# Latent attention on one core: the maxima's way from a column to a row, and the order of a step's blocks

## The chip, the cores and the metric

One Trainium2 chip, one of its cores. The metric is the time of one execution on the device in microseconds. The kernel computes two transformer layers in one launch; the change touches one phase of the second.

## The reference, cut to what matters

The input is 8 batches of 512 tokens of 128 numbers. The phase in question is the second layer's attention, 16 heads of 8 numbers, whose keys and values come from a latent of 32:

```python
def _L1_attn_ref(x, Wq, bq, Wl, bl, Wk, bk, Wv, bv, Wo, bo):
    q = (x @ Wq + bq).reshape(B, S, H, Dh)
    latent = x @ Wl + bl
    k = (latent @ Wk + bk).reshape(B, S, H, Dh)
    v = (latent @ Wv + bv).reshape(B, S, H, Dh)
    scores = jnp.einsum('bihd,bjhd->bhij', q, k) * SCALE
    attn = jax.nn.softmax(scores, axis=-1)
    out = jnp.einsum('bhij,bjhd->bihd', attn, v).reshape(B, S, D)
    out = out @ Wo + bo
    return out
```

Around it: x = x + attention 0 (with positions taken from the scores) + experts 0 (2 of 8); then, on a layer norm of that, x = x + this attention + experts 1 (4 of 32, and shared ones).

## The kernel before

`two_layers` runs the phases one behind another: norm, the first attention, its experts, norm with the latent's projections (`latent_programs`), `latent_attention_phase`, experts. Each phase is a block with one program for each engine: PE (TensorE), DVE (VectorE), ACT (ScalarE), POOL (GpSimd) and SP, which only issues DMAs. Engines wait for one another by semaphores that count up; those of this phase start at 1, hence the many "+ 1".

**Units and groups.** A unit m is one head of one batch: 8 x 16 = 128 units. Four units u = 0 to 3 make a group `it`, of which there are 32. For a group, `q_parts[:, r, u, :]` and `k_parts[:, r, :]` (r is `it` modulo 2) hold q and k as stacked rows: 96 rows of high and low parts of the numbers, and row `MAX` = 96, where k has ones and q has the negated maximum of each query's scores. So a product over all rows gives the score less its maximum. SP loads a group by 15 DMAs (L1727: 3 pieces of k; L1732: 12 pieces of q, 8 partitions each) once the group two before it is used up (L1724).

**The two score products.** `scores` (L1858) makes, for one of four blocks of 128 queries, the scores by 512 keys in `scores_ps`; DVE reduces them to the negated maximum of each query, a column of 128 partitions (L1779). `scores_by_keys` (L1875) makes, for one of four blocks of 128 keys, the scores by 512 queries less the maxima, in `turned_ps`; ACT takes the exponential of it into `probsT` (L1822). It needs the maxima as a row along queries. Both PSUM tiles have two halves, so a block c waits for the reduction, or the exponential, of block c - 2 of the same stream.

**The maxima's way.** `turn_maxima` (L1861) turns the four columns of a unit by four fp32 matmuls with the identity into one row of `max_ps`, and ACT copies that row to row `MAX` of `q_parts` (`max_row`, L1826). PE waits for it ahead of the unit's first `scores_by_keys` (L1872).

**The rest of a unit.** `weigh` (L1888) multiplies half of the probabilities of a pair of heads by their values, four matmuls into four bands of `out_ps`; a ones column gives the sums. A group further: ACT copies `out_ps` out (`keep_out`), PE spreads the sums over the rows (`sums`, L1895), DVE takes four reciprocals, one behind each of four reductions of a unit (`invert`, L1789), POOL multiplies (`normalise`, L1749), and PE multiplies by Wo (`output`, L1905, with a row of biases once in four groups, L1903). POOL also scatters a tile of tokens for the experts once a unit (L1752) and copies values for `weigh` (`own_values`, L1743).

**The order.** Each engine's program goes through the same steps, one for each unit n = 4 it + u (`all_steps`). PE's step is: for c = 0 to 3, `scores_by_keys` of unit n and `scores` of unit n + 2, block c; behind c = 0 `turn_maxima` of unit n + 1; in even steps behind c = 1 and c = 3 a half weighing of units n - 2 and n - 1; after the step `sums` (u = 2) or `output` (u = 1). DVE reduces unit n + 2 in step n, with the reciprocals between in u = 3; ACT does the exponentials of unit n and the row of unit n + 1. The queues run in the order written.

## Time and profile before

| | us |
|---|---|
| median of 3 runs | 3335.2 |
| lowest and highest | 3331.54, 3335.5 |
| the profiled execution | 3330.7 |
| its span | 3329.0 |

The profile shows one execution. "Busy" is the time in which an engine had an instruction under way; an instruction's idle time before it is put down to whoever released it last. PE's matmuls overlap, so their starts tell more than their lengths. PEld is the loading of weights, beside PE. SPq rows are the issues of DMAs on SP's queue; the DMA itself lands later. PEclk is the share of full clock that was granted to PE.

### The profile page before, as it was taken

What the parts mean: (1) busy time and instruction counts of PE and PEld (TensorE: products, weight loads), DVE (VectorE), ACT (ScalarE), POOL (GpSimd) and SP (SyncE); (2) the same over time, 40 slices, a digit from 0 to 9 for tenths busy, and PEclk for the clock granted to TensorE, in tenths of its full rate; (3) what the DMA queues carried; (4) which work ended last, traced back from release to release, by engine and by line L of the source; (5) the groups of instructions that cost most, each with busy time, mean ns of one, the idle gap of its engine ahead of it and who ended that gap; (6) DMA issues with size and microseconds to landing.
All of it is one profiled execution on the core that took longest, in us unless ns stands there. A gap on an engine that the chain in (4) does not pass through costs nothing. (4 is left out here: it accounts for less than half of the span.)

```text
span 3329.0 us, 50341 instructions
## 1 busy us (share of the span) xinstructions
PE 2756.3 (83%) x13411; PEld 1640.6 (49%) x13412; DVE 2585.6 (78%) x3168; ACT 2044.0 (61%) x4073; POOL 1461.7 (44%) x1329
## 2 busy tenths in 40 slices
PE   4688888888888888888888669945999999998998
PEld 3354544454544545454545456632444444445984
DVE  5899999999999999999999535666566656664546
ACT  2588888888888888888888624413555555553321
POOL 2455555555555555555555300442222222221176
PEclk9899899989899999999998789957999999999999
DMA  6000000000000000000000031243011101111552
GB/s 244 18 25 23 23 23 24 24 24 24 24 24 24 24 24 24 24 24 24 24 24 23 14 111 49 78 116 110 25 32 30 30 27 32 30 28 52 157 163 69
DMA packets 195749, 156.93 MB, mean 47 GB/s; under 512 B 27484, under 2 KB 169554, under 8 KB 194258
## 3 DMA queue, kind: packets, MB, share of 16 engines
q1 hardware_dynamic: 183378, 130.78, 12.7%
q0 software_dynamic: 12288, 25.19, 2.7%
q8 instruction: 34, 0.56, 0.1%
q14 instruction: 49, 0.40, 0.0%
HBM read 80.37 MB, written 58.72 MB: 42 GB/s over the span
## 5 line engine op out<-in xcount | busy, mean ns | idle before, releaser
L1153 DVE COPY_PREDICATED cw_table_ps<-cw_masks,cw_table_ps 128x1024 f32<-128x1024 int16 (+5 forms) x384 | 540.7, 1408 | 51.3 <-DVE cw_table_ps L1153 1.7
L1353 PE MATMUL cw_scores_ps<-cw_kT,cw_qT 128*128 128x512 f32 x1024 | 553.3, 668 | 24.6 <-ACT cw_kT L1220 16.9
L1779 DVE TENSOR_REDUCE la_neg_max<-la_scores_ps 128x1 f32<-128x512 f32 x512 | 339.1, 679 | 271.1 <-PE la_scores_ps L1858 268.8
L1822 ACT ACTIVATE la_probsT<-la_turned_ps 128x512 f32<-128x512 f32 x512 | 294.4, 598 | 325.8 <-PE la_turned_ps L1875 324.2
L1372 PE MATMUL cw_turn_ps<-ident,cw_probs 128*128 128x128 f32 x2048 | 319.0, 306 | 180.8 <-ACT cw_probs L1280 113.3
L1234 ACT COPY cw_logits<-cw_scores_ps 128x1024 f32<-128x1024 f32 x256 | 258.9, 1011 | 294.2 <-PE cw_scores_ps L1353 294.2
L1372 PEld LDWEIGHTS cw_turn_ps<-ident,cw_probs 128*128 128x128 f32 x2048 | 254.7, 156 | 321.1 <-issue 161.7
L1280 ACT ACTIVATE cw_probs<-cw_logits,cw_neg_max 128x512 f32<-128x512 f32 x512 | 364.1, 727 | 12.4 <-DVE cw_neg_max L1160 9.2
L1060 POOL CAST cw_shift_f<-cw_shift 128x1280 bf16<-128x1280 int16 x64 | 80.0, 1250 | 588.8 <-DVE cw_masks L1137 588.8
L1353 PEld LDWEIGHTS cw_scores_ps<-cw_kT,cw_qT 128*128 128x128 f32 x1024 | 200.3, 216 | 188.8 <-issue 154.3
L1160 DVE TENSOR_REDUCE cw_neg_max<-cw_logits 128x4 f32<-128x2048 f32 x128 | 290.4, 2269 | 0.0
L1228 ACT COPY cw_probsT<-cw_turn_ps 128x512 f32<-128x512 f32 x512 | 274.8, 593 | 3.5 <-PE cw_turn_ps L1372 3.4
L1875 PE MATMUL la_turned_ps<-la_q_parts,la_k_parts 128*128 128x512 f32 x512 | 256.7, 502 | 14.3 <-ACT la_probsT L1822 14.3
L1384 PE MATMUL cw_out_ps<-cw_probsT,cw_v 128*64 128x512 f32 x1024 | 251.1, 611 | 5.3 <-ACT cw_probsT L1228 5.3
L1858 PE MATMUL la_scores_ps<-la_k_parts,la_q_parts 96*128 96x512 f32 x512 | 218.3, 428 | 13.1 <-DMA la_q_parts<-latent_q 11.7
L1083 POOL TENSOR_TENSOR cw_frac<-cw_frac,cw_slope 128x1280 f32<-128x1280 f32 x64 | 185.6, 2899 | 89.2 <-ACT cw_slope L1262 89.2
L1124 DVE TENSOR_TENSOR_SCAN cw_lead<-cw_g_sig,cw_cap 128x1368 f32<-128x1368 f32 x64 | 192.0, 3001 | 26.4 <-ACT cw_g_sig L1246 26.4
L1171 DVE TENSOR_TENSOR_SCAN cw_table_ps<-cw_keep,cw_table_ps 128x1368 f32<-128x1368 bf16 x64 | 192.7, 3011 | 2.2
L1088 POOL TENSOR_TENSOR cw_logits<-cw_logits,cw_frac 128x1280 f32<-128x1280 f32 x64 | 185.5, 2898 | 13.4 <-POOL cw_frac L1083 13.4
L1875 PEld LDWEIGHTS la_turned_ps<-la_q_parts,la_k_parts 128*128 128x128 f32 x512 | 98.5, 193 | 183.8 <-ACT la_probsT L1822 108.9
L1078 POOL TENSOR_TENSOR attn_out<-cw_y,attn_out 128x512 f32 (+1 forms) x128 | 163.0, 1273 | 56.8 <-ACT cw_y L1270 37.9
L2544 POOL DMA_INDIRECT ex_got<-expert_y,plan_slots x128 | 123.1, 962 | 144.2 <-DMA expert_y<-ex_y_out 105.4
(244 smaller groups left out, 5573.3 us busy)
## 6 DMA issues: line engine op xcount, KB each, us to landing
cw_x_batch<-xn_T SPq DMA_DIRECT2D x64, 256.0 KB, 2.4
expert_x<-attn_out SPq DMA_DIRECT2D x6, 2048.0 KB, 30.3
ex_x_in<-expert_x SPq DMA_DIRECT2D x48, 256.0 KB, 3.2
expert_y<-ex_y_out SPq DMA_DIRECT2D x48, 256.0 KB, 2.2
cw_wout<-Wout_dram SPq DMA_DIRECT2D x256, 32.0 KB
la_k_parts<-latent_k SPq DMA_DIRECT2D x96, 64.0 KB
la_q_parts<-latent_q SPq DMA_DIRECT2D x384, 16.0 KB
expert_x<-attn_out SPq DMA_DIRECT2D x5, 1024.0 KB, 10.6
```

What stands on the lines that cost most here:

```text
L1153: dve.copy_predicated(rows[:, :, far + 1:H1][:, :, ::-1], masks[:, i, :, far + 1:H1][:, :, ::-1], rows[:, :, 1:H1 - far][:, :, ::-1]).then ...
L1160: dve.tensor_reduce(neg_max[:, h], logits[:, k, h * TB:(h + 1) * TB], AX.X, ALU.max, negate=True).then_inc(max_ready, 1)
L1228: act.copy(probsT[:, c, :], turn_ps[:, c % 2, :]).then_inc(probs_ready, 1)
L1234: act.copy(logits[:, k, b:R:TB, :], scores_ps[:]).then_inc(logits_ready, 1)
L1280: act.activation(probs[:, h, b].rearrange("p c k -> p (c k)"), logits[:, k, h * TB + b, :], ACT.Exp, bias=neg_max[:, h, b:b + 1], accum_ou ...
L1353: op = pe.matmul(scores_ps[:, h, :], qT[:, k, b * P:(b + 1) * P], kT[:, h], start=True, stop=True)
L1372: op = pe.transpose(turn_ps[:, c % 2, b * P:(b + 1) * P], probs[:, h, b, c], core.ident[:])
L1384: pe.matmul(out_ps[half, :], v[:, c, h * DH:(h + 1) * DH], probsT[:, c, :], start=(c < 2), stop=(c >= TB - 2)).then_inc(out_done, 1)
L1779: dve.tensor_reduce(neg_max[:, s, b:b + 1], scores_ps[:, b % 2, :], AX.X, ALU.max, negate=True).then_inc(max_done, 1)
L1822: act.activation(probsT[:, u, c, :], turned_ps[:, c % 2, :], ACT.Exp).then_inc(exp_done, 1)
L1858: pe.matmul(scores_ps[:, c % 2, :], q_parts[0:MAX, r, u, c * P:(c + 1) * P], k_parts[0:MAX, r, :], start=True, stop=True).then_inc(scores_ ...
L1875: pe.matmul(turned_ps[:, c % 2, :], k_parts[:, r, c * P:(c + 1) * P], q_parts[:, r, u, :], start=True, stop=True).then_inc(turned, 1)
```

## The change

`turn_maxima`, `max_ps`, `max_row` and their semaphores go. `neg_max` gets a place for each of the four units of a group. SP issues, for each unit, four DMAs (`load_maxima`): each, once DVE has reduced block b, takes that column of 128 words to its 128 places in row `MAX` of `q_parts`. PE waits for the four of a unit ahead of its first `scores_by_keys`, and DVE for those of the unit four back before it reduces into the same place. On SP's queue a group's load now stands between the maxima of its predecessor's units 1 and 2. PE's step has one half weighing behind c = 1 in every step, and `sums` or `output` behind c = 2. ACT's copy of `out_ps` comes behind the fourth exponential of its unit, no longer ahead of it.

```diff
--- before.py
+++ after.py
@@ -1460,7 +1460,7 @@
         self.bo_row = sb("bo_row", [1, TB, P])
         self.sum_rows = sb("sum_rows", [P, P])
         self.counted = {n: nc.alloc_semaphore(name="la_" + n) for n in (
-            "zeroed", "parts0", "parts1", "vh_ready", "scores_done", "max_done", "max_turned", "max_rows", "turned", "exp_done",
+            "zeroed", "parts0", "parts1", "vh_ready", "scores_done", "max_done", "max_rows0", "max_rows1", "max_rows2", "max_rows3", "turned", "exp_done",
             "weighed", "out_kept", "sum_done", "inv_ready", "aT_ready", "y_done", "y_added")}
 
 
@@ -1668,7 +1668,7 @@
 
         v, wo, vh, k_parts = la.v, la.wo, la.vh, la.k_parts
         q_parts = sb("q_parts", [P, 2, HG, S], F32R)
-        neg_max = sb("neg_max", [P, 2, TB])
+        neg_max = sb("neg_max", [P, HG, TB], F32R)
         probsT = sb("probsT", [P, HG, TB, S])
         out_sb = sb("out", [P, S])
         inverse = sb("inverse", [P, S])
@@ -1676,7 +1676,6 @@
 
         scores_ps = ps("scores_ps", [P, 2, S])
         turned_ps = ps("turned_ps", [P, 2, S])
-        max_ps = ps("max_ps", [P, S])
         sums_ps = ps("sums_ps", [P, S])
         y_ps = ps("y_ps", [P, S])
         out_ps = ps("out_ps", [P, S])
@@ -1687,7 +1686,7 @@
         MAX = 3 * F
         zeroed = sem("zeroed")
         vh_ready, scores_done, max_done = sem("vh_ready"), sem("scores_done"), sem("max_done")
-        max_turned, max_rows = sem("max_turned"), sem("max_rows")
+        max_rows = [sem(f"max_rows{u}") for u in range(HG)]
         turned, exp_done, weighed = sem("turned"), sem("exp_done"), sem("weighed")
         out_kept, sum_done, inv_ready, aT_ready = sem("out_kept"), sem("sum_done"), sem("inv_ready"), sem("aT_ready")
         y_done, y_added = sem("y_done"), sem("y_added")
@@ -1717,7 +1716,9 @@
             @block.sync
             def _(sp):
                 q_words, k_words = q_parts.bitcast(F32), k_parts.bitcast(F32)
-                for it in range(ITS):
+                maxima_words = neg_max.bitcast(F32)
+
+                def load_group(it):
                     b, g, r = it // GROUPS, it % GROUPS, it % 2
                     sp.wait_ge(zeroed, 2 * min(it, 1) + 3)
                     if it >= 2:
@@ -1731,6 +1732,20 @@
                             at = t * F + u * DH
                             sp.dma_start(q_words[at:at + DH, r, u, :], la.q_rows[b, part, head]).then_inc(parts_loaded[r], 16)
 
+                def load_maxima(m):
+                    r, u = m // HG % 2, m % HG
+                    for b in range(TB):
+                        sp.wait_ge(max_done, TB * m + b + 2)
+                        sp.dma_start(q_words[MAX:MAX + 1, r, u, b * P:(b + 1) * P], maxima_words[:, u, b:b + 1],
+                                     allow_slow_non_contiguous=True).then_inc(max_rows[u], 16)
+
+                load_group(0)
+                load_group(1)
+                for m in range(UNITS):
+                    if m % HG == 2 and 2 <= m // HG + 1 < ITS:
+                        load_group(m // HG + 1)
+                    load_maxima(m)
+
             @block.gpsimd
             def _(pool):
                 def own_values(m, u):
@@ -1772,11 +1787,12 @@
 
             @block.vector
             def _(dve):
-                def maxima(m, u, between=None):
-                    s = u % 2
+                def maxima(m, it, u, between=None):
+                    if exists(m - HG):
+                        dve.wait_ge(max_rows[u], 16 * TB * it + 1)
                     for b in range(TB):
                         dve.wait_ge(scores_done, TB * m + b + 2)
-                        dve.tensor_reduce(neg_max[:, s, b:b + 1], scores_ps[:, b % 2, :], AX.X, ALU.max,
+                        dve.tensor_reduce(neg_max[:, u, b:b + 1], scores_ps[:, b % 2, :], AX.X, ALU.max,
                                           negate=True).then_inc(max_done, 1)
                         if between is not None:
                             between(b)
@@ -1798,7 +1814,7 @@
                     n = it * HG + u
                     between = (lambda i: invert(it - 1, i)) if u == 3 and group(it - 1) else None
                     if exists(n + 2):
-                        maxima(n + 2, (u + 2) % HG, between)
+                        maxima(n + 2, it if u < 2 else it + 1, (u + 2) % HG, between)
                     elif between is not None:
                         for i in range(TB):
                             between(i)
@@ -1821,10 +1837,6 @@
                             act.wait_ge(weighed, 2 * TB * (pair - 1) + 1)
                         act.activation(probsT[:, u, c, :], turned_ps[:, c % 2, :], ACT.Exp).then_inc(exp_done, 1)
 
-                def max_row(m, r, u):
-                    act.wait_ge(max_turned, m + 2)
-                    act.copy(q_parts[MAX:MAX + 1, r, u, :], max_ps[0:1, :]).then_inc(max_rows, 1)
-
                 def keep_out(it):
                     act.wait_ge(weighed, TB * HG * (it + 1) + 1)
                     act.wait_ge(sum_done, it + 1)
@@ -1835,15 +1847,9 @@
                     it = b * GROUPS + g
                     n = it * HG + u
                     if exists(n):
-                        exponentials(n, b, g, u, (0, 1))
-                    if exists(n + 1):
-                        max_row(n + 1, g % 2 if u < HG - 1 else 1 - g % 2, (u + 1) % HG)
-                    if exists(n):
-                        exponentials(n, b, g, u, (2,))
+                        exponentials(n, b, g, u, range(TB))
                     if u == 1 and group(it - 1):
                         keep_out(it - 1)
-                    if exists(n):
-                        exponentials(n, b, g, u, (3,))
 
                 all_steps(act, step)
 
@@ -1858,18 +1864,10 @@
                     pe.matmul(scores_ps[:, c % 2, :], q_parts[0:MAX, r, u, c * P:(c + 1) * P], k_parts[0:MAX, r, :],
                               start=True, stop=True).then_inc(scores_done, 1)
 
-                def turn_maxima(m, u):
-                    pe.wait_ge(max_done, TB * (m + 1) + 1)
-                    pe.wait_ge(max_rows, m + 1)
-                    for b in range(TB):
-                        op = pe.matmul(max_ps[0:1, b * P:(b + 1) * P], neg_max[:, u % 2, b:b + 1], core.ident[:],
-                                       start=True, stop=True)
-                    op.then_inc(max_turned, 1)
-
-                def scores_by_keys(m, g, u, c):
+                def scores_by_keys(m, b, g, u, c):
                     r = g % 2
                     if c == 0:
-                        pe.wait_ge(max_rows, m + 2)
+                        pe.wait_ge(max_rows[u], 16 * TB * (b * GROUPS + g + 1) + 1)
                     if c >= 2 or exists(m - 1):
                         pe.wait_ge(exp_done, TB * m + c)
                     pe.matmul(turned_ps[:, c % 2, :], k_parts[:, r, c * P:(c + 1) * P], q_parts[:, r, u, :],
@@ -1910,20 +1908,19 @@
                     it = b * GROUPS + g
                     n = it * HG + u
                     ahead = (b, g, u + 2) if u < 2 else (b, g + 1, u - 2) if g < GROUPS - 1 else (b + 1, 0, u - 2)
-                    last = (it, u - 2) if u >= 2 else (it - 1, u + 2)
+                    half = u % 2
+                    last = (it, 0) if u >= 2 else (it - 1, 2)
                     for c in range(TB):
                         if exists(n):
-                            scores_by_keys(n, g, u, c)
+                            scores_by_keys(n, b, g, u, c)
                         if exists(n + 2):
                             scores(n + 2, *ahead, c)
-                        if u % 2 == 0 and c % 2 == 1 and exists(n - 2):
-                            weigh(n - 2, *last, c // 2)
-                        if c == 0 and exists(n + 1):
-                            turn_maxima(n + 1, (u + 1) % HG)
-                    if u == 2 and group(it - 1):
-                        sums(it - 1)
-                    if u == 1 and group(it - 2):
-                        output(*((b, g - 2) if g >= 2 else (b - 1, g + 2)))
+                        if c == 1 and exists(n - 2 - half):
+                            weigh(n - 2 - half, *last, half)
+                        if c == 2 and u == 2 and group(it - 1):
+                            sums(it - 1)
+                        if c == 2 and u == 1 and group(it - 2):
+                            output(*((b, g - 2) if g >= 2 else (b - 1, g + 2)))
 
                 all_steps(pe, step)
```

## Rows read from the trace of the kernel before

**Rows 1.** The page's first part: each engine's busy us, share, instructions.

```profile
PE 2756.3 (83%) x13411; PEld 1640.6 (49%) x13412; DVE 2585.6 (78%) x3168; ACT 2044.0 (61%) x4073; POOL 1461.7 (44%) x1329
```

**Rows 2.** Windows view, latent attention; the last columns are PEclk, DMA share, GB/s.

```profile
2336.00:3046.00 710.00, 661.96 (x3372) 310.16 (x3371) 438.93 (x637) 376.80 (x668) 189.60 (x281) 0.97 0.10 29
```

**Rows 3.** Windows view, two whole groups from k0 of u3 to the next.

```profile
2433.55:2454.80 21.25, 19.92 (x108) 9.58 (x107) 14.38 (x21) 11.85 (x21) 6.05 (x9) 1.00 0.12 32
2410.73:2433.55 22.82, 21.51 (x109) 10.01 (x107) 13.78 (x20) 11.86 (x21) 6.04 (x9) 0.93 0.10 30
```

**Rows 4.** Timeline (start us, length us, engine line op), plain steps of PE.

```profile
2442.42 0.50 PE L1875 MATMUL la_turned_ps<-la_q_parts,la_k_parts 128*128 128x512 f32 x1
...
2442.75 0.40 PE L1858 MATMUL la_scores_ps<-la_k_parts,la_q_parts 96*128 96x512 f32 x1
...
2442.99 0.40 PE L1875 MATMUL la_turned_ps<-la_q_parts,la_k_parts 128*128 128x512 f32 x1
...
2443.56 1.06 PE L1888 MATMUL la_out_ps<-la_probsT,la_vh 128*32 128x512 f32 x8
...
2444.55 0.50 PE L1875 MATMUL la_turned_ps<-la_q_parts,la_k_parts 128*128 128x512 f32 x1
...
2448.03 1.05 PE L1905 MATMUL la_y_ps<-la_wo,la_aT 128*128 128x128 f32 x8
...
2448.84 0.48 PE L1875 MATMUL la_turned_ps<-la_q_parts,la_k_parts 128*128 128x512 f32 x1
```

**Rows 5.** Timeline of u3 and u0: DVE, SP's queue, PE behind them.

```profile
2434.18 0.39 PE L1858 MATMUL la_scores_ps<-la_k_parts,la_q_parts 96*128 96x512 f32 x1
...
2434.61 0.69 DVE L1779 TENSOR_REDUCE la_neg_max<-la_scores_ps 128x1 f32<-128x512 f32 x1 [1.70 <-PE la_scores_ps L1858]
...
2436.24 0.69 DVE L1779 TENSOR_REDUCE la_neg_max<-la_scores_ps 128x1 f32<-128x512 f32 x1
...
2437.23 1.23 SPq L1727 DMA_DIRECT2D la_k_parts<-latent_k  x3
...
2438.50 4.05 SPq L1732 DMA_DIRECT2D la_q_parts<-latent_q  x12
...
2439.80 1.03 PE L1865 MATMUL la_max_ps<-ident,la_neg_max 128*1 128x128 f32 x8 [0.91 <-DVE la_neg_max L1779]
2440.51 0.63 DVE L1779 TENSOR_REDUCE la_neg_max<-la_scores_ps 128x1 f32<-128x512 f32 x1
...
2440.76 0.50 PE L1875 MATMUL la_turned_ps<-la_q_parts,la_k_parts 128*128 128x512 f32 x1
```

**Rows 6.** Groups by line, 2318:3046: busy us, mean ns, idle before <-releaser.

```profile
L1875 PE MATMUL la_turned_ps<-la_q_parts,la_k_parts 128*128 128x512 f32 x512 | 256.7, 502 | 14.3 <-ACT la_probsT L1822 14.3
...
L1865 PE MATMUL la_max_ps<-ident,la_neg_max 128*1 128x128 f32 x1024 | 138.4, 280 | 27.3 <-DVE la_neg_max L1779 27.2
...
L1826 ACT CAST la_q_parts<-la_max_ps 1x512 fp32r<-1x512 f32 x128 | 73.3, 573 | 20.9 <-PE la_max_ps L1865 17.8
```

**Rows 7.** Small DMAs: timelines, issues (last number: us to landing), packets.

```profile
2205.71 1.82 SPq L1503 DMA_DIRECT2D lat_bq_col<-bq_dram  x4
...
2319.87 1.65 SPq L1732 DMA_DIRECT2D la_q_parts<-latent_q  x5
...
2322.91 1.22 PE L1858 MATMUL la_scores_ps<-la_k_parts,la_q_parts 96*128 96x512 f32 x2 [11.68 <-DMA la_q_parts<-latent_q]
...
router_rhs<-centroidT_dram SPq DMA_DIRECT2D x1, 4.0 KB, 1.6
...
bias_cols<-b_cols_dram SPq DMA_DIRECT2D x1, 12.0 KB, 2.9
router_rhs<-router_wT_dram SPq DMA_DIRECT2D x1, 16.0 KB, 2.1
...
q1 hardware_dynamic: 2240, 0.09, 33.7%
```

**Rows 8.** Windows view, the low stretch of the clock in the slower group.

```profile
2418.00:2421.40 3.40, 3.40 (x12) 1.09 (x12) 1.02 (x2) 1.17 (x2) 2.14 (x2) 0.50 0.23 59
```

## What the change should do to the time

> **What bounds the kernel now.** I read the page's busy shares first [rows 1]: PE leads. Only the latent attention is touched. Its first score stands at 2322.91 us [rows 7], and in the stretch that I take for it, to 3046, PE is busy for 662 of 710 us, DVE for 439, ACT for 377 [rows 2]. A busy PE is not PE at its peak, so next I read one group (four units, u0 to u3) in order of time. I write k0 to k3 for the matmuls into turned_ps (L1875), s0 to s3 for those into scores_ps (L1858). The stretch 2433.55 to 2454.80 runs from the k0 of one u3 to the next: 21.25 us [rows 3]. The group ahead of it takes 22.82 with a low clock in it. 32 x 21.25 is 680 us; some 13 groups of the second kind (below) and the bias row of y, once in four groups, make up the phase's 710.
>
> What PE does costs by starts, not by durations [rows 4]: k to s 0.33 us, s to the next k 0.24, so a pair that follows a pair costs 0.57; a block of plain fp32 behind a pair adds the last 0.1 of it and itself: a half weighing 1.0 (2443.56 to 2444.55), four turned maxima 0.96 (2439.80 to 2440.76 [rows 5]), an output 0.8 (2448.03 to 2448.84). Sums are a block of like size, 0.9. Where does PE wait? Twice, both in u3 and u0. DVE has a reciprocal between the maxima there: its reductions start at 2434.61, 2436.24 and, three further on, 2440.51, a pitch of 1.63 and then 1.42 us, where a plain reduction takes 0.69 [rows 5], and the turning at 2439.80 stood 0.91 us idle for the last of them. The waits view sums that wait to 27.2 us, and that of k for ACT to 14.3 [rows 6]. So the phase is bound by PE's own queue, with DVE as the limit across u3 and u0.
>
> **Removed.** turn_maxima: 1024 matmul records, 138.4 us busy [rows 6]; on PE's queue 0.96 us in each of the four steps, 3.85 us of the 21.25. The copy of the row on ACT (L1826, 128 x 0.57 us [rows 6]) goes too; ACT is busy 377 of 710, so I cost it at nothing, except that it stands ahead of exponentials: k's whole wait for ACT, 14.3 us or 0.4 a group [rows 6], I let go with it.
>
> **Moved.** One half weighing a step, not two in u0 and u2; sums and output go from a step's end to behind its third pair. The same instructions, no more blocks than before: nothing in sum. All that they wait for is older than before: weigh reads probabilities complete one step ago. Behind the later weighing stand ACT's reuse of probsT (needed at the next even step, weighed at c = 1 of the step before), and POOL's own_values with the scatter behind it, up to 2.1 us later; POOL is busy 190 of 710 us [rows 2], its scatters' landing hidden in a step of 4 to 5 us; cost nothing, and one step's slack is left. keep_out moves behind u1's last exponential (in the frame below it ends at 12.1 + 1.15 + 0.6 = 13.85) and the weighing of u2 needs it at 13.9. Cost nothing; if that cover is gone, 0.6 us a group, the copy's own length.
>
> The sum for PE without any wait: 21.25 - 3.85 - 0.91 - 0.40 is 16.1. DVE doesn't allow that, so I lay out the new order, 0 being the k0 of u3. u3: s0 0.33, k1 0.57, s1 0.81, weigh 1.14, k2 2.14, s2 2.47, k3 2.71; DVE's reductions end at 1.43, 3.06, 4.47, 5.87 by the pitches above (DVE starts 0.43 behind s, 2434.18 to 2434.61 [rows 5]); s3 needs the second: 3.12. u0: k0 3.4, s0 needs the third, 4.5; s1 the fourth, 5.9; weigh 6.25, k2 7.25, s3 8.06. u1: k0 8.4, weigh 9.6, k2 10.6, output 11.3, k3 12.1, k0 of u2 due at 12.7. u2 then takes 4.3 by the same steps. A group is 17.0 us, if no row of maxima comes late: 4.25 less.
>
> **Added: the DMAs.** 512 on SP's queue, each a column of 128 words into one row, and no row of the trace shows one. Issue: the nearest are the column loads lat_bq_col, 0.42 us each with 0.04 between them, 0.47 a piece [rows 7]; four are 1.87 us a unit. From issue to use: the last piece of the first group was issued at about 2321.2 (five from 2319.87, 0.34 apart) and its first score started at 2322.91, 1.7 us later; router_rhs landed after 1.6 and 2.1 [rows 7]. Bounds: 1.6 below; above, the second bias_cols load, 2.9 us [rows 7]. I take 1.7: it is the row of the same queue, the same tile and the same waiting engine, from issue to use. How long the packets take to drain: the two bias_cols loads' stretch of 4.1 us (1892.9 to 1897) has 2240 packets at 33.7% of 16 engines' time [rows 7], which is 9.9 ns each; spread over 16 engines 128 cost 0.08 us, on one engine 1.3 us.
>
> Who waits? k0 of each unit. The last maximum of u0 (reduced at 0.75) is issued at 0.8 and usable at 2.5; k0 of u0 comes at 3.4. That of u1 (5.87) is usable at 7.7; needed at 8.4. That of u3 is safe by 2 us. The one of u2 isn't: SP issues load_group of the next group just ahead of it, 3 k pieces and 12 q pieces, 1.23 + 0.04 + 4.05 = 5.3 us [rows 5], and that can't start before the maxima of u1 are issued, 6.35. Today it starts freely at the end of u3's k3. So SP is free at 11.7, the four columns of u2 (ready since 9.25) go out at 11.7, 12.2, 12.6, 13.1, and k0 of u2 starts at 13.1 + 1.7 = 14.8 in place of 12.7: 2.1 us of new wait in each group, with PE's whole queue behind it, the scores of the next group included. The group is 19.1 us, 2.15 less than now; in 31 groups 67 us.
>
> **The clock.** The granted clock is 0.97 over 710 us [rows 2], so 43 us stood at half speed (1.2 for 2.4 GHz), some 13 stretches of 3.4 us each [rows 8]. The one shown follows the sparse part of u3 and u0, PE with pairs and waits alone; a group with one is 1.57 us longer [rows 3]. The new order keeps that sparse part (2.7 to 6.2) and adds a second one, 12.1 to 15.9, around the new wait. I take twice as many stretches: 13 more, 20 us. Bounds: none more (0), and one for each sparse part, 64 in all (51 more, 80 us).
>
> **Forecast.** 67 - 20 = 47 us less. The profiled execution took 3330.7 us (span 3329.0 and 1.7 around it), 4.5 under the median of 3335.2; the difference is taken off the median: 3288.
>
> **Against the change, a rule.** The pitch and the landing above are rows of other shapes, and 128 separate packets are what the change asks for. The Trainium skill, DMA: Bandwidth & Descriptors, section Rules for kernel authors, warns against turning data by "a plain DMA with a rearranged access pattern (19× difference)" and says that a last dimension with gaps goes as one descriptor an element. Its section on why a DMA increments its semaphore by 16 gives the engines as the largest count up to 16 that divides the slowest dimension of both sides; by that a column of 128 uses 16, if the row is carried as 128 elements, and 1 if it isn't. No run here shows which; the first is what the forecast rests on, the second is rival A, both priced by rows.
>
> **Rivals.**
> A. The columns drain on one engine (or into one partition in turn), 1.28 us each. Then u2's four leave from 11.7 on and are usable at 11.7 + 1.7 + 4 x 1.28 = 18.5: 5.8 us of wait; u0's four, the first ready at -1.15, at 5.7 against 3.4: 2.3; u1's last at 8.9 against 8.4: 0.5. The group is 17.0 + 8.6 = 25.6, 4.35 more than now: 31 x 4.35 is 135, some 3470. For it: no row shows this shape. Against: in rows 7 no column load took long. The point from which slower is reached, for a mere latency x over 1.7: x + (x - 0.9) + (x - 0.7) = 2.15, x = 1.25, so 2.95 us from issue to use, just above bias_cols' 2.9. Chance of A or a latency over 2.95: 0.2.
> B. The wait of u2 is the same, but the clock falls in both sparse parts of each group: 64 stretches, 67 - 80 = 13 us slower at worst; with 47 of them, 14 us faster. 3321 to 3348, about no change. For it: two sparse parts; against: only 13 of 32 groups fall now with the same part. Chance 0.12.
> C. No row comes late (load pieces issue faster, or the columns pass them): 17.0 a group, 132 us less, 3203 to 3225 with the clock. The SP order in the diff speaks against it. Chance 0.06.
>
> **Chances and range.** The forecast's own case, 3265 to 3315 (issue to use 1.6 to 2.4 us, stretches 13 to 39), has 0.62. With C below and A and B above, 3240 to 3385 leaves C's 0.06 and the greater part of A's tail out, about 0.2. A measurement of this kernel tells some 0.2% (7 us) from no change. Faster 0.73 (forecast, C, part of B), same 0.05, slower 0.22.
>
> **What would show it.** Right: no L1865 and L1826; in the waits view k (L1875) waiting for a DMA into la_q_parts some 31 times, 2 us each; SP's queue with four column issues of about 0.42 behind each load_group; groups of 19.1, clean ones; u3 and u0 paced by DVE. Wrong: such waits at u0, u1 and u3 (latency or drain, A); L1875 with no DMA wait (C); a granted clock under 0.93 in the phase (B); issues of more than 0.5 us, or a landing over 2.9 us. Outside the phase nothing should move.

## Result and the profile after

| | before | after |
|---|---|---|
| median of the runs | 3335.2 us | 3312.7 us (3312.0 to 3314.4) |
| ratio to before, 95% interval | | 0.9936 (0.9918 to 0.9953) |
| profiled execution / its span | 3330.7 / 3329.0 us | 3312.0 / 3310.3 us |
| first load of the phase to the experts' first load | 733.5 us | 710.7 us |
| mean group, k0 of u3 to the next (31 groups) | 22.18 us | 21.62 us |

The change makes the kernel 22.6 us faster, 0.64%. The forecast was 47 us: direction and range held, the size was over twice too large.

The page of after, first part and clock slices (shares of the span; tenths of full clock in 40 slices):

```profile
PE 2671.2 (81%) x12387; PEld 1591.1 (48%) x12388; DVE 2577.3 (78%) x3168; ACT 1974.3 (60%) x3945; POOL 1461.7 (44%) x1329
...
PEclk9899998999998999999999779967888898988999
```

PE has 1024 matmuls fewer than in [rows 1] and 85 us less busy time, ACT 70 less. PE alone lost over four times what the span lost. The windows view of the same phase (us, busy us of PE, PEld, DVE, ACT, POOL, then granted clock, DMA share, GB/s), to set beside [rows 2] and [rows 3]:

```profile
2336.00:3026.00 690.00, 577.36 (x2368) 262.71 (x2367) 431.10 (x637) 306.33 (x541) 189.61 (x281) 0.88 0.16 30
2340.00:2880.00 540.00, 452.70 (x1850) 205.79 (x1849) 338.17 (x501) 240.49 (x425) 149.15 (x224) 0.88 0.17 31
2714.05:2734.42 20.37, 17.14 (x78) 7.64 (x77) 14.04 (x21) 9.56 (x18) 6.05 (x9) 1.00 0.18 33
```

The granted clock of the phase fell from 0.97 to 0.88 (1.2 GHz for 2.4 in a quarter of it). The third line is the only whole group at full clock but the phase's last, and it has the bias row of y in it; in two kernels below (e3, e6) whose full-clock groups are the same but for work inside the wait, a group without that row takes 19.80 us, against 21.25 in [rows 3]. PE is idle for 3.2 of its 20.4 us, against 1.3 of 21.25. For what? Lines of the phase (busy us, mean ns, idle before and its releaser) and its waits (us in total, times, longest):

```profile
L1873 PE MATMUL la_turned_ps<-la_q_parts,la_k_parts 128*128 128x512 f32 x512 | 265.2, 519 | 77.1 <-DMA la_q_parts<-la_neg_max 75.4 <-ACT la_probsT L1838 0.7
L1864 PE MATMUL la_scores_ps<-la_k_parts,la_q_parts 96*128 96x512 f32 x512 | 240.7, 472 | 45.2 <-DVE la_neg_max L1795 32.9 <-DMA la_q_parts<-latent_q 12.0 <-ACT la_probsT L1838 0.2
...
PE la_turned_ps L1873 <- DMA la_q_parts<-la_neg_max: 73.6, 26, 4.7
```

L1865 and L1826 of [rows 6] are gone, and with them 27 of PE's idle and 14 of the wait for ACT. In their place k waits 75 us for the maxima's DMA, 73.5 of it in 25 waits at k0 of u2 and 1.8 at the phase's very first k; the mean matmul is longer at both lines for the low clock (519 against 502 ns at L1873). The tile view of la_q_parts has the new DMA itself (issue in ns, min/median/max):

```profile
L1739 SPq DMA_DIRECT2D la_q_parts<-la_neg_max x512: 468/513/1194, 2328.9 to 3010.2; - x171
...
DMA to landing us min/median/max: 1.9/1.9/3.1
```

And the timeline of one group, u1 to u2, shows the wait and what follows it (start us, length us, engine, line):

```profile
2610.52 1.47 SPq L1728 DMA_DIRECT2D la_k_parts<-latent_k  x3
...
2612.03 4.04 SPq L1733 DMA_DIRECT2D la_q_parts<-latent_q  x12
...
2613.95 1.07 PE L1886 MATMUL la_out_ps<-la_probsT,la_vh 128*32 128x512 f32 x8
...
2616.11 2.41 SPq L1739 DMA_DIRECT2D la_q_parts<-la_neg_max  x4
...
2616.67 0.40 PE L1864 MATMUL la_scores_ps<-la_k_parts,la_q_parts 96*128 96x512 f32 x1
...
2619.98 0.79 PE L1873 MATMUL la_turned_ps<-la_q_parts,la_k_parts 128*128 128x512 f32 x1 [2.91 <-DMA la_q_parts<-la_neg_max]
2620.57 0.63 PE L1864 MATMUL la_scores_ps<-la_k_parts,la_q_parts 96*128 96x512 f32 x1
...
2621.98 1.94 PE L1886 MATMUL la_out_ps<-la_probsT,la_vh 128*32 128x512 f32 x8
```

SP issues 15 load pieces ahead of the four columns of u2, as forecast; PE stands 2.91 us at k0 of u2. Then k takes 0.79, not 0.50, and the half weighing 1.94, not 1.07: u2, the unit that nothing holds up, runs at half speed right behind the idle stretch, as its granted clock (0.50) says.

```profile
2619.62:2626.45 6.83, 6.47 (x17) 2.86 (x17) 2.08 (x3) 1.79 (x3) 0.00 (x0) 0.50 0.10 10
```

**The books of the 18.7 us of span.** A full-clock group is 1.45 us shorter: 31 x 1.45 = 45 less. Low clock: in the order-alone kernel below, whose groups have none, mean minus full-clock group is 21.50 - 21.25 = 0.25 (the bias row, less what the short first and last groups save); before has 22.18 - 21.25 - 0.25 = 0.68 for the clock, after 21.62 - 19.80 - 0.25 = 1.57: 31 x 0.89 = 28 more. The first and last units outside these 31 groups give 5.5 (22.9 for the phase less the 17.4 of the groups). The norm ahead ends 2.0 us later and the experts behind take 2.2 more, neither touched by the diff. 45 - 28 + 5.5 - 4.2 is 18, against 18.7. The 28 are a low figure: the 0.25 isn't the same in both, since the bias row adds 1.25 us to a group of before (22.50 for 21.25) and 0.57 to one of after (20.37 for 19.80), and after's last group is short (16.29). Taken group by group (each one's time over its full-clock length, bias row apart) the clock costs some 21 us in before and 56 in after, 35 more, and the bias rows and the last group give 7 back.

### The profile page after: what moved, and what is told of

The parts are those of the page before. It is cut to its first block and busy times, and to the rows that moved or that the text cites. A ratio compares the mean times of both kernels' runs of the same rounds, so it can differ in the third digit from the quotient of the medians.

```text
span 3310.3 us, 48393 instructions
## 1 busy us (share of the span) xinstructions
PE 2671.2 (81%) x12387; PEld 1591.1 (48%) x12388; DVE 2577.3 (78%) x3168; ACT 1974.3 (60%) x3945; POOL 1461.7 (44%) x1329
## 5 line engine op out<-in xcount | busy, mean ns | idle before, releaser
L1795 DVE TENSOR_REDUCE la_neg_max<-la_scores_ps 128x1 fp32r<-128x512 f32 x512 | 334.2, 674 | 258.8 <-PE la_scores_ps L1864 257.7
L1873 PE MATMUL la_turned_ps<-la_q_parts,la_k_parts 128*128 128x512 f32 x512 | 265.2, 519 | 77.1 <-DMA la_q_parts<-la_neg_max 75.4
L1864 PE MATMUL la_scores_ps<-la_k_parts,la_q_parts 96*128 96x512 f32 x512 | 240.7, 472 | 45.2 <-DVE la_neg_max L1795 32.9
L1873 PEld LDWEIGHTS la_turned_ps<-la_q_parts,la_k_parts 128*128 128x128 f32 x512 | 106.7, 209 | 272.9 <-ACT la_probsT L1838 100.6
L1758 POOL COPY la_vh<-la_v 128x32 f32<-128x32 f32 x128 | 26.7, 209 | 441.5 <-PE la_out_ps L1886 335.8
```

Of the source, the lines that this page charges most:

```text
L1795: dve.tensor_reduce(neg_max[:, u, b:b + 1], scores_ps[:, b % 2, :], AX.X, ALU.max, negate=True).then_inc(max_done, 1)
L1864: pe.matmul(scores_ps[:, c % 2, :], q_parts[0:MAX, r, u, c * P:(c + 1) * P], k_parts[0:MAX, r, :], start=True, stop=True).then_inc(scores_ ...
L1873: pe.matmul(turned_ps[:, c % 2, :], k_parts[:, r, c * P:(c + 1) * P], q_parts[:, r, u, :], start=True, stop=True).then_inc(turned, 1)
```

## The experiments

The kernels below ran in three sets, each together with the kernel before, on chips where the median of before was 3331.8 (e1, e3, e4, e5), 3334.8 (e6 to e9) and 3334.5 (e10 to e12); "gain" is against that median, and gains are what is compared below. "Low" is the time at half clock from the first k to the last, added up over the phase, with the number of stretches, but without the 3 to 5 us of a stretch that is under way at the first k in every kernel; a "full-clock group" has neither low clock nor bias row.

| kernel | median us | ratio to before (95%) | gain us | full-clock group | mean group | low us (stretches) |
|---|---|---|---|---|---|---|
| before | 3335.2 |  |  | 21.25 | 22.18 | 48 (13) |
| after | 3312.7 | 0.9936 (.9918 to .9953) | 22.6 | 19.80 | 21.62 | 157 (29) |
| e4, order alone | 3312.4 | 0.9938 (.9922 to .9955) | 19.4 | 21.25 | 21.50 | 0 |
| e5, DMA alone | 3308.6 | 0.9924 (.9908 to .9941) | 23.3 | 20.85 | 21.63 | 154 (29) |
| e3, both fills | 3268.9 | 0.9809 (.9793 to .9826) | 62.9 | 19.80 | 20.31 | 20 (6) |
| e6, fill in the wait | 3268.5 | 0.9796 (.9780 to .9812) | 66.3 | 19.80 | 20.26 | 38 (10) |
| e7, fill in the sparse part | 3321.8 | 0.9956 (.9939 to .9972) | 13.0 |  | 22.00 | 150 (29) |
| e10, e5 with fill in the wait | 3312.5 | 0.9941 (.9924 to .9957) | 22.1 | 20.87 | 21.62 | 130 (27) |
| e12, loads behind u2's columns | 3354.4 | 1.0070 (1.0052 to 1.0089) | -19.9 | 21.2 | 22.93 | 181 (31) |
| e1, loads among the columns | 3231.2 | 0.9700 (.9684 to .9716) | 100.6 | 18.42 | 19.03 | 44 (12) |
| e8, e1 with fills | 3228.5 | 0.9678 (.9662 to .9694) | 106.3 | 18.42 | 18.92 | 3 (1) |
| e9, e1 with six loads on ACT | 3187.1 | 0.9556 (.9540 to .9572) | 147.7 | 16.93 | 17.56 | 14 (4) |
| e11, e9 in the old order | 3252.6 | 0.9754 (.9738 to .9770) | 81.9 | 17.63 | 19.65 | 133 (24) |

**The two parts apart.** e4 is the kernel before with only PE's and ACT's new order (cut: `output` and ACT's copy move as in the change):

```diff
...
-                        if u % 2 == 0 and c % 2 == 1 and exists(n - 2):
-                            weigh(n - 2, *last, c // 2)
+                        if c == 1 and exists(n - 2 - half):
+                            weigh(n - 2 - half, *last, half)
...
+                        if c == 2 and u == 2 and group(it - 1):
+                            sums(it - 1)
...
```

> The kernel before with only the change's order of blocks: a half weighing in every step, sums or output behind the third pair, ACT's copy of out_ps behind the fourth exponential; the maxima are still turned on PE and copied by ACT. Theory (the order is worth nothing by itself, as the prediction costed it): within 10 us of 3335. Rival (the order carries the gain): near 3312.

A gain of 19.4 us: nearly that of the whole change, though nothing is taken away. Windows of e4:

```profile
2340.00:2880.00 540.00, 499.72 (x2666) 243.44 (x2666) 350.08 (x506) 299.97 (x530) 147.97 (x222) 1.00 0.11 31
2433.61:2454.84 21.23, 19.62 (x108) 9.68 (x106) 13.94 (x20) 11.90 (x22) 6.01 (x9) 1.00 0.11 32
```

The full-clock group is the 21.25 of before, so the step "the same instructions, no more blocks: nothing in sum" is right for PE's queue and wrong for the time: the granted clock is 1.00 throughout these groups. No stretch at half speed is left in them, and in before those cost 31 x 0.68 = 21 us. Which part of the order does it (the weighings spread over the steps, sums and output further ahead, or ACT's copy later) isn't separated.

e5 is the complement: after's DMAs with before's order (the same diff, reversed).

> The changed kernel with the order of blocks of before: both half weighings in u0 and u2, sums and output at the step's end, ACT's copy ahead of the fourth exponential; the maxima go by DMA. Theory (the DMA way carries gain and loss): within 10 us of 3312, with the same wait for the columns of u2. Rival (the order carries the gain): near 3335. Rival (the order hides part of the wait): slower than 3322.

A gain of 23.3, so the parts do not add: 19 and 23, and together 23.

```profile
2340.00:2880.00 540.00, 452.81 (x1854) 201.68 (x1853) 335.64 (x501) 236.95 (x426) 149.72 (x224) 0.89 0.17 31
```

The clock is as low as in after, but not for the same reason. In after 22 of the 29 low stretches begin in the wait for u2's columns or within 1.4 us behind it; in e5 18 of 29 begin in u0, behind the sparse part, as all 13 of before do, and 9 just behind k0 of u2. Two kernels below, e10 and e11, keep the old order with the wait mostly filled, or gone, and still have 130 and 133 us of low time. So without the turning on PE the old order alone is enough to lower the clock, and in the new order the wait is: each by itself undoes what the new order had bought in e4.

**Is it the wait or the sparse part that lowers the clock?** Both fills of e3 are matmuls into a PSUM bank that nobody reads: two of 512 columns ahead of k0 of u2, where PE only waits, and one of 256 behind three of the score matmuls of u3 and u0, where PE waits for DVE. e6 has the first alone, e7 the second alone.

```diff
+        fill_ps = ps("fill_ps", [P, S])
...
+                def fill(columns, times=1):
+                    for _ in range(times):
+                        pe.matmul(fill_ps[:, 0:columns], core.ident[:], core.xnT[:, 0:columns], start=True, stop=True)
...
+                        if c == 0 and u == 2 and exists(n):
+                            fill(S, 2)
                         if exists(n):
                             scores_by_keys(n, b, g, u, c)
+                        if (u, c) in ((3, 3), (0, 0), (0, 1)) and exists(n):
+                            fill(S // 2)
```

> The changed kernel with added work on PE that no result needs, fp32 products with the identity into a spare bank: two of 512 columns ahead of k0 of u2, where PE waits for the DMA, and one of 256 columns in each of the three places of u3 and u0 where PE waits for DVE. Theory (the missing gain went to the clock, which falls behind sparse parts): time at low clock falls from 157 us to under 60, the waits stay covered by the added work, and the kernel gets faster by 25 to 50 us, 3262 to 3288, though PE has more to do. Rival (low clock is only where PE waits anyway and costs nothing): 3312 or slower by what of the filling isn't covered, up to 3330.

> The changed kernel with the added work at the DMA wait alone: two fp32 products of 512 columns ahead of k0 of u2, none in u3 and u0. About 20 of the 29 low stretches of the changed kernel begin around k0 of u2, and these are the long ones. Theory (the new wait makes most of the low clock): low time from 157 to 40 to 70 us, time 3270 to 3290. Rival (the sparse part that DVE sets is what drops it): low time over 100 us, 3300 or more.

> The counterpart: the added work in the three places of u3 and u0 alone, 256 columns each, none at the DMA wait. Theory: low time stays over 90 us, time 3295 to 3312. Rival: low time under 60, 3270 to 3285.

e3 gains 62.9 and e6 66.3, which is 40 and 44 us more than after, with more work on PE. e7 gains 13.0, 10 less than after and less than expected. The windows of e6, then of e7:

```profile
2340.00:2880.00 540.00, 487.34 (x2081) 226.21 (x2080) 361.06 (x539) 256.51 (x456) 157.22 (x236) 0.97 0.18 33
2409.59:2429.39 19.80, 17.58 (x79) 8.21 (x78) 13.43 (x20) 9.55 (x18) 6.05 (x9) 1.00 0.19 34
```

```profile
2340.00:2880.00 540.00, 464.11 (x1967) 229.70 (x1968) 333.44 (x495) 238.15 (x420) 145.00 (x217) 0.89 0.17 30
```

Work in the wait lifts the clock from 0.88 to 0.97; work in the sparse part of u3 and u0 leaves it at 0.89: no stretch begins in u0 any more (7 did in after), and all 29 begin around k0 of u2. So in the changed kernel it is mostly the new DMA wait that lowers the clock, and not the sparse part that I had seen before. The price follows: 1.36 us a group for (157 - 38) / 31 = 3.8 us of low time, 0.35 us for each, and 42 us over 31 groups. The same sum for before and e4 is 0.68 / (48 / 31) = 0.44. The Trainium skill describes in TensorE: Matmul & The Clock Gate, section HAM oscillation, a kernel whose wait for a DMA in each turn of its loop makes the next turn start at the low clock; e6 agrees, by 0.97 against 0.88. The old order (e10, e11) has its low clock without such a wait.

**Who makes the wait?** e1 takes the 15 load pieces of the next group apart and issues them in u1 between the columns, 4, 5 and 6 at a time:

```diff
...
                     for b in range(TB):
                         sp.wait_ge(max_done, TB * m + b + 2)
                         sp.dma_start(q_words[MAX:MAX + 1, r, u, b * P:(b + 1) * P], maxima_words[:, u, b:b + 1],
                                      allow_slow_non_contiguous=True).then_inc(max_rows[u], 16)
+                        if todo and b == 1:
+                            sp.wait_ge(turned, TB * HG * (ahead - 1) + 1)
+                        if b >= 1:
+                            n = (0, 4, 5, 6)[b]
+                            load(todo[:n])
+                            todo = todo[n:]
...
```

> The changed kernel, but on SP's queue the 15 pieces of the next group's load no longer stand in one block between the maxima of u1 and u2: four go behind the second column of u1, five behind the third, six behind the fourth. Same DMAs, same data. Theory (the wait of u2 comes from SP's order): the columns of u2 leave as soon as DVE has them, k0 of u2 has no or nearly no DMA wait (75 us in the changed kernel), and with the second sparse part gone the time at low clock falls from 157 us to under 100; 3312 - 75 - 10 or so: 3225 to 3245. Rival (the columns themselves take long, wherever they stand): the wait stays over 50 us, 3300 or more. Rival (the DVE-bound part swallows it): the wait goes and the time stays over 3290.

A gain of 100.6, 78 more than after, the wait at u2 down from 73.5 us in all to 7.6. The rest sits at k0 of u1, 33.7 us in 23 groups. Timeline of one of them:

```profile
2712.97 0.47 SPq L1746 DMA_DIRECT2D la_q_parts<-la_neg_max  x1
...
2713.49 2.18 SPq L1734 DMA_DIRECT2D la_q_parts<-latent_q  x6
...
2715.00 0.50 PE L1884 MATMUL la_turned_ps<-la_q_parts,la_k_parts 128*128 128x512 f32 x1 [1.41 <-DMA la_q_parts<-la_neg_max]
```

From issue to use are 2.03 us. It isn't the DMA that is slow, but SP's queue that is full: the last column of u1 goes out behind nine load pieces.

e12 puts the whole of load_group behind u2's columns, not ahead of them:

```diff
-                    if m % HG == 2 and 2 <= m // HG + 1 < ITS:
-                        load_group(m // HG + 1)
                     load_maxima(m)
+                    if m % HG == 2 and 2 <= m // HG + 1 < ITS:
+                        load_group(m // HG + 1)
```

> The changed kernel with the next group's load, still one block of 15, behind the maxima of u2 on SP's queue instead of ahead of them. Theory (what counts is how much SP must issue between k3 of u3 and the scores of the next group's first unit): k0 of u2 no longer waits for a column, but s0 behind it waits for the load, which is issued from about 9.8 to 15.1 in the prediction's frame and usable at 17: a wait of 3.5 to 4 us in place of 2.8, 31 x 1: 3330 to 3360. Rival (pieces of load land in time and only the columns matter): 3230 to 3260.

Slower than before, by 19.9 us. Its waits view has the same wait at the next consumer, s0 of the next group:

```profile
PE la_scores_ps L1864 <- DMA la_q_parts<-latent_q: 108.7, 30, 4.7
```

So the 15 pieces must neither stand ahead of the columns nor behind them. e9 takes six of them off SP: e1 with nine pieces there (3, 2 and 4 at a time), and ACT issuing q of heads 2 and 3, two pieces ahead of each of the first three exponentials of u0.

```diff
...
+                        for c in range(TB):
+                            if loads and c < 3:
+                                for v, t in todo[2 * c:2 * c + 2]:
+                                    load_q(*((b, g + 1) if g < GROUPS - 1 else (b + 1, 0)), v, t)
+                            exponentials(n, b, g, u, (c,))
...
```

> The kernel with the load's pieces between u1's columns, but six of the 15 pieces, q of heads 2 and 3, are issued on ACT's queue, two ahead of each of the first three exponentials of u0; SP has nine left, three, two and four behind u1's second, third and fourth column. Theory (the wait left at k0 of u1, 1.3 us a group, is SP's queue being full from u3's k3 to u2's k0): the wait goes, a clean group goes from 18.4 to about 17.2 us, 3190 to 3205. Rival (ACT's issues, 0.3 to 0.5 us each, hold up its exponentials and PE behind them): 3225 or more.

3187.1 us, 4.4% under before, the fastest here and 3.8% under after; the waits at k0 of u1 fall from 33.7 to 3.8 us. Windows of e9:

```profile
2340.00:2880.00 540.00, 500.59 (x2278) 232.84 (x2276) 415.26 (x620) 289.76 (x524) 181.61 (x273) 0.99 0.20 38
2413.57:2430.50 16.93, 15.86 (x76) 7.51 (x75) 13.43 (x20) 9.39 (x18) 6.21 (x10) 1.00 0.23 44
```

16.93 us is the 17.0 that the prediction laid out for the new order if no row comes late. The Trainium skill, DMA: Bandwidth & Descriptors, section Issuing engines are not separate DMA queues, says that issuing from several engines only saves the sequencer's time, "usually small relative to the DMA itself". The trace agrees that it is the sequencer's time, and differs on its size: six pieces are some 2 us of SP's queue, and e9 gains 47 us more than e1.

**What the order is worth without the wait.** e11 is e9 in the old order of PE and ACT.

> The fastest kernel so far (pieces between u1's columns, six on ACT's queue, 3187 us) with the order of blocks of before: half weighings behind c = 1 and c = 3 of u0 and u2, sums and output at the step's end, ACT's copy of out_ps ahead of the fourth exponential. Theory (with the wait gone the order is worth what it is between the clean groups, 1 us each, and its sparse steps lose clock): 3215 to 3240. Rival (the order is worth nothing by itself): 3187 to 3195.

A gain of 81.9, 66 less than e9 and a larger loss than expected. Windows of e11, its full-clock group and one with low clock:

```profile
2340.00:2880.00 540.00, 489.09 (x2045) 219.21 (x2043) 370.50 (x554) 262.13 (x471) 162.01 (x243) 0.89 0.18 34
2783.70:2801.34 17.64, 15.63 (x76) 7.44 (x75) 13.34 (x20) 9.37 (x17) 6.05 (x9) 1.00 0.20 38
2427.66:2447.95 20.29, 18.38 (x77) 8.09 (x75) 14.03 (x21) 9.47 (x17) 6.04 (x9) 0.83 0.18 34
```

The full-clock group is 0.7 us longer, 22 us of the 66; the other 44 go with the clock, 0.89 against 0.99. All 24 low stretches of e11 begin in u0, where no DMA wait is left. So "nothing in sum" fails twice.

**Two misses on the price of the low clock.** e8 is e1 with the sparse part's fill and one of 512 columns at k0 of u1; e10 is e5 with the fill of e6.

> The kernel with the load's pieces between u1's columns (3231 us, 44 us at low clock, a wait of some 1.3 us a group left at k0 of u1) with added work: 256 columns in the three places of u3 and u0, 512 ahead of k0 of u1. Theory (what is left of low clock costs about half of its length, 20 us): low time under 10 us, 3210 to 3220. Rival (the clock isn't worth anything there): 3231 or more.

> The kernel with the DMA way and the old order of blocks (3308.6 us, 154 us at low clock) with the added work at the wait: two fp32 products of 512 columns ahead of k0 of u2. Theory (low clock that falls in u0 is taken back by a shorter wait at u2 and costs little, so this kernel has less to win than the changed one, whose clean group is 19.8 us against 20.85 here): 31 groups of 20.85 + 0.31 against a mean of 21.63 now are 15 us less, 3290 to 3300. Rival (low clock costs the same wherever it falls, 44 us as in the changed kernel): 3265 to 3275.

e8 took the low time from 44 to 3 us and gains 6 more than e1 (3 by the medians themselves), where 0.35 for each would give 14. e10 gains 1 less than e5, with low time from 154 to 130. Both missed what was expected. The traces show why for e5 and e10: what a stretch costs depends on where it falls. In e5's timeline a slow stretch shortens the next wait:

```profile
2576.79 0.50 PE L1875 MATMUL la_turned_ps<-la_q_parts,la_k_parts 128*128 128x512 f32 x1 [3.81 <-DMA la_q_parts<-la_neg_max]
...
2589.89 1.93 PE L1888 MATMUL la_out_ps<-la_probsT,la_vh 128*32 128x512 f32 x8
...
2599.19 0.51 PE L1875 MATMUL la_turned_ps<-la_q_parts,la_k_parts 128*128 128x512 f32 x1 [0.49 <-DMA la_q_parts<-la_neg_max]
```

One group waits 3.81 us at k0 of u2; the next has its half-speed weighing ahead of that place, and waits 0.49. Three whole groups of e5, the first at full clock, the second with 6.8 us at half clock in u0, the third with 3.4 us of it just behind k0 of u2:

```profile
2603.99:2624.83 20.84, 15.86 (x77) 7.52 (x75) 13.94 (x21) 9.36 (x17) 6.05 (x9) 1.00 0.17 32
2517.51:2538.34 20.83, 18.73 (x77) 8.21 (x75) 14.03 (x21) 9.47 (x17) 6.04 (x9) 0.84 0.16 32
2495.12:2517.51 22.39, 17.69 (x77) 8.03 (x75) 13.44 (x20) 9.47 (x17) 6.05 (x9) 0.92 0.16 30
```

Low clock ahead of a wait is paid out of the wait and costs nothing (20.83 for 20.84); behind it, in u2, 3.4 us of it cost 1.55. The other whole groups of e5 without the bias row agree: ten more with 6.8 us in u0 take 20.84 to 21.47, four more with one stretch in u2 22.38 to 23.84 (the dearer three also wait 0.7 us or more longer). Where there is no such wait, u0 is as dear as u2: 1.57 us for 3.4 in before, 1.55 in e11 (19.19 for 17.64). In e10 the added work fills the wait: one stretch instead of nine is left in u2, but 6.8 us in u0 now make the group 22.3 instead of 20.87, so the one pays for the other. e8 rids e1 of its stretches in u1, which cost some 1.4 us each in four groups, but five of its own groups take 18.85 to 18.99 at full clock, 0.5 us over 18.42; I take it that the added work costs these, which isn't separated.

## Why the prediction came out as it did

- **Direction and bound: right.** PE's queue bounds the phase; taking 3.85 us of turning a group from it, with the waits for it, is a gain. Outside the phase 4 us moved in stages that the diff doesn't touch, and I have no cause for them.
- **DVE as the pace of u3 and u0: right.** The units from k0 to k0 in after are 3.56 and 4.81 us (median) where 3.4 and 5.0 were laid out. e9 has 3.56, 4.96, 4.22 and 4.26 for u3, u0, u1 and u2. (By its own steps the layout's s1 of u3 belongs at 0.90, not 0.81, and its s3 of u0 at 8.15, not 8.06; nothing rests on either.)
- **A new wait at k0 of u2, and only there, behind load_group: right in place** (25 waits there; outside u2 only the phase's first k and 0.2 us), **too small in size.** The step "issued at 11.7 ..., 13.1 + 1.7 = 14.8: 2.1 us of new wait" failed. Where no low clock comes ahead of it, k0 of u2 starts in after at 15.8 in the prediction's frame (3.56 + 4.81 + 7.41), and e9, without the wait, has it at 12.7, as laid out: the wait is 3.1. SP comes to the loads on time (at 6.3, 6.35 forecast). Then three terms are too short: the 15 loads hold SP for 5.6 us, not 5.3, the four columns start 1.81 us apart from first to last, not 1.41, and the last one's issue to use is 2.07, not 1.7. That is 1.0 us together. u2 at full clock gave 0.3 back (4.02 for 4.3). The group is 19.8, not 19.1: 0.7 x 31 = 22 us of the 28 by which the forecast's 47 exceed the span's 18.7. By the bounds, 1.6 to 2.9, the DMA was inside; my choice was near the low end.
- **The clock: 28 us against 20** (35 taken group by group), inside the bounds of 0 to 80, but near only by luck, and the step "I take twice as many stretches: 13 more" failed in kind. I counted stretches (26 forecast, 29 came) at 3.4 us each. 17 lasted 6.8, so that low time went from 48 to 157 us where 26 would have been 88. At my price, 1.57 us for 3.4, the 109 us more would have been 50; those in u0 cost less, as the wait behind them took them up. And I gave the sparse part of u3 and u0 and the wait half of the stretches each: 7 began in u0, 22 around the wait. e7 filled the sparse part and was slower, e6 filled the wait and got 44 us.
- **"Moved: nothing in sum": wrong, and hidden by the sum.** Order alone is worth 19 us (e4), 66 when no row comes late (e11 to e9). In the change itself its worth vanishes (e5 and after gain the same 23): in the new order the DMA wait lowers the clock, in the old one its own sparse part does. A prediction that had given it 20 us on top would have been further off: the parts can't be summed one by one when all of them work through one clock.
- **Rival A: refuted.** Landing 1.9 us for 128 words, and in after no wait at u1 or u3 and 0.2 us at u0 behind the phase's first. The Trainium skill's warning on plain DMAs that turn data (DMA: Bandwidth & Descriptors, Rules for kernel authors) didn't decide at this size; what cost was the place in SP's queue. With issue to use at 2.0 the point of 2.95 was not near. That A's threshold counted only latency was too kind: e12 is slower than before (1.0070) at the same latency, by its queue's order alone.
- **Rival B: true but for its time.** A low clock around the new wait too is what happened, with a clock of 0.88, under the 0.93 named as its sign. 29 stretches came and not 47, but they are so long that the low time is B's (157 us; 47 of 3.4 are 160). The time came out 8 us under B's best, 3321: its price for a stretch was too high and its wait, the forecast's, too short, and the two errors nearly cancel.
- **Rival C: not in this kernel,** but e9 builds its condition, and 17.0 us a group was right.

**Open.** What in a step makes the clock fall in one group and not in the next: the stretches are counted, not derived. Averaged over a kernel, a microsecond at half clock costs 0.44 us in before, 0.41 in e11, 0.31 in after, 0.25 in e1 and e12 and 0.1 in e5 and e10 (mean less full-clock group less 0.25, over the low time of a group; rough, since the 0.25 is e4's); the order of these fits where their stretches fall, but I didn't sum it place by place. Which of the three moves of the new order carries e4 is open. Outside the phase 4.2 us have no cause. Spreading DVE's reciprocals, which pace u3 and u0, wasn't tried, nor was one DMA for the four columns of a unit.

## What to carry to other kernels

When a small transfer takes the place of an engine's work, lay out the issuing queue in order of time as carefully as the engine: here 15 load pieces ahead of four columns cost more than the columns, and spreading them among the columns and over two queues gave 125 us on top of the change's 23. Look where the bound engine is left idle just ahead of its densest stretch, since there a wait is paid a second time in its clock; low clock just ahead of a wait costs little. And don't book a mere reordering at nothing: run it alone.

## What the runs showed of the hardware

- The order of the same blocks moved the granted clock: 0.97 before, 1.00 in e4, with a full-clock group equal to 0.02 us.
- A stretch of 3.4 us at half clock cost 1.5 to 1.6 us where PE bound the time (before, e11, u2 of e5), and one of 6.8 us cost 0.0 where a wait stood behind it (e5, 20.83 us for 20.84).
- Matmuls that nobody reads, put into a wait, made a kernel 44 us faster (after to e6), the clock going from 0.88 to 0.97. In e10, with the old order, the same work left it at 0.91.
- A column of 128 words from one SBUF tile to a row of another: 0.51 us of SP's queue at the median (0.47 the least), 1.9 us to landing (3.1 the most), 2.0 to 2.1 from issue to use. The landing lies among those of small loads of other shapes, 1.6 to 2.9; the issue is a little longer than their 0.42 [rows 7].
